# Last step: the order of ScalarE's work on tile 5 and on the short tile

## The diff under test

In the last step, at j = 5 (NT - 2), the evacuation of the short tile (g0 + 6) is issued after `gates_zn` of tile 5, not before it. Every other call stays where it was, on all engines.

```diff
                         gate_r(g0 + j, j, FILLED)
                         if last and j == NT - 2:
                             fill_last(0, psR, r_ready, r_filled)
-                        if j < NT - 1:
+                        if j < (NT - 2 if last else NT - 1):
                             evac(g0 + j + 1, WIDTH[j + 1], psAgg[(j + 1) % 2])
                         if last:
                             gates_zn(g0 + j, j, FILLED, fill_next=(j == NT - 2))
+                            if j == NT - 2:
+                                evac(g0 + j + 1, WIDTH[j + 1], psAgg[(j + 1) % 2])
                         else:
                             rest_and_parts(s, j, FILLED)
```

## The program it belongs to

```python
def step(h, _):
    messages = h[col] @ W_msg.T + b_msg
    agg = jax.ops.segment_sum(messages, row, num_segments=num_nodes)
    gi = agg @ W_ih.T + b_ih
    gh = h @ W_hh.T + b_hh
    i_r, i_z, i_n = jnp.split(gi, 3, axis=-1)
    h_r, h_z, h_n = jnp.split(gh, 3, axis=-1)
    r = jax.nn.sigmoid(i_r + h_r)
    z = jax.nn.sigmoid(i_z + h_z)
    n = jnp.tanh(i_n + r * h_n)
    h_new = (1.0 - z) * n + z * h
    return (h_new, None)
h, _ = jax.lax.scan(step, x, None, length=NUM_STEPS)
...
x = x + h
```

## Where the time went without the edit

| what | value |
|---|---|
| time of the profiled execution | 644.59 us |
| its span | 641.9 us |
| TensorE, VectorE, ScalarE busy over the span | 588.2, 396.8, 222.5 us |
| last matmul of the short tile's aggregation ends | 629.95 |
| tile 5: argument of tanh written (L724) | 628.18 |
| short tile's r, h, i, z products, first start to last end | 630.28 to 631.92 |
| short tile's i sum ends (its group starts 631.03, 0.39 us) | 631.42 |
| ScalarE's short z fill starts (L1046, 0.35 us) | 630.83 |
| tile 5: new h starts (L751, 0.67 us) | 633.70 |
| short tile: tanh 0.38 us from 633.82, new h 0.27 us from | 634.88 |
| tile 5's four transposes, 1.13 us in the chain, from | 634.43 |
| tile 4's four transposes, 0.60 us, from | 628.16 |
| `x` added to tile 5 from | 635.58 |
| granted TensorE clock 633 to 634, 634 to 634.5 | 1.00, 0.76 |

### One profiled run, no edit

How to read it: one execution, slowest core, us unless ns; L and a number is a source line. 1 busy time by engine, 2 the same in 40 slices (tenths; PEclk the granted TensorE clock), 3 DMA queues, 4 the chain that set the end, 5 groups by cost and what they waited for, 6 DMA issues and landing times.

```text
span 641.9 us, 8540 instructions
## 1 busy us (share of the span) xinstructions
PE 588.2 (92%) x3359; PEld 306.5 (48%) x3359; DVE 396.8 (62%) x717; ACT 222.5 (35%) x421; POOL 33.9 (5%) x33
## 2 busy tenths in 40 slices
PE   2277989998899999999989999999999999999994
PEld 1164555565554454444444444445444455444453
DVE  6979999999953785777784333353333344333334
ACT  0597966666646421122231111131111122111121
POOL 2485000000000000000000000000000000000000
PEclk9999999999999999999999999999999999999997
DMA  5149887977880230000022000022000024000111
GB/s 136 40 96 200 131 162 135 154 136 134 143 155 1 49 55 2 0 1 0 2 49 54 0 2 0 1 50 53 0 0 0 0 49 98 25 0 17 32 33 54
DMA packets 124231, 36.07 MB, mean 56 GB/s; under 512 B 115777, under 2 KB 122976, under 8 KB 124194
## 3 DMA queue, kind: packets, MB, share of 16 engines
q1 hardware_dynamic: 123474, 33.94, 28.0%
q0 software_dynamic: 720, 1.61, 0.9%
HBM read 5.28 MB, written 1.60 MB: 11 GB/s over the span
## 4 chain that ended last, share of the span: by engine, by line
PE 68%; DVE 22%; ACT 5%; issue 3%; DMA 1%; DVEq 0%; ACTq 0%
PE ps L1339 40%; DVE adj L659 16%; PE ps L1357 12%; PE ps L1365 2%; ACT adj L968 2%; PE ps L1301 1%; PE ps L1307 1%; PE ps L1303 1%; PE ps L1306 1%; PE ps L1304 1%; PE ps L1300 1%; DVE msgs L801 1%; PE ps L1252 1%; PE ps L1212 1%; DVE work L659 1%
## 5 line engine op out<-in xcount | busy, mean ns | idle before, releaser
L1339 PE MATMUL ps<-adj,msgs 126*128 126x504 f16 (+2 forms) x1400 | 269.0, 352 | 1.4 <-ACT work L1070 1.4
L1339 PEld LDWEIGHTS ps<-adj,msgs 126*128 126x128 f16 (+1 forms) x1400 | 126.7, 98 | 144.8 <-issue 11.5
L659 DVE TENSOR_TENSOR adj<-work,adj 128x3072 f16<-128x3072 f16 (+1 forms) x129 | 138.5, 1158 | 5.3 <-PE ps L1212 5.3
L719 DVE SCALAR_TENSOR_TENSOR work<-ps,cols,work 128x504 f32<-128x504 f32 (+1 forms) x35 | 23.9, 682 | 186.3 <-PE ps L1357 153.3
L1212 PE MATMUL ps<-adj 128*128 128x150 f16 x972 | 80.9, 222 | 20.6 <-DVE adj L659 15.3
L1212 PEld LDWEIGHTS ps<-adj 128*128 128x128 f16 x972 | 63.8, 99 | 63.2 <-DVE adj L659 26.9
L1252 PE MATMUL ps<-adj,msgs 126*128 126x504 f16 x288 | 83.9, 375 | 0.0
L987 ACT ACTIVATE msgs<-ps 128x450 f16<-128x450 f32 x132 | 71.7, 550 | 32.9 <-PE ps L1212 31.1
L1040 ACT ACTIVATE work<-ps,cols 128x504 f32<-128x504 f32 (+1 forms) x34 | 21.8, 641 | 154.8 <-PE ps L1357 141.7
L1357 PE MATMUL ps<-work,WihT 128*128 128x504 f32 (+1 forms) x132 | 59.1, 529 | 0.0
L1070 ACT ACTIVATE work<-ps 128x504 f32<-128x504 f32 (+1 forms) x28 | 15.2, 543 | 122.4 <-PE ps L1339 51.2
(11 more groups left out here) (154 smaller groups left out, 439.8 us busy)
## 6 DMA issues: line engine op xcount, KB each, us to landing
msgs<-in_x_dram SPq DMA_DIRECT2D x6, 252.0 KB
out_dram<-msgs SPq DMA_DIRECT2D x6, 252.0 KB
msgs<-msgs SPq DMA_TRANSPOSE x28, 3.1
adj<-msgs SPq DMA_TRANSPOSE x19, 5.7
adj<-in_L_gnn_W_ih_dram SPq DMA_DIRECT2D x1, 192.0 KB, 3.0
adj<-in_L_gnn_W_hh_dram SPq DMA_DIRECT2D x1, 192.0 KB, 3.2
adj<-in_dst_dram,adj POOLq DMA_INDIRECT x10, 5.8
msgs<-adj SPq DMA_TRANSPOSE x7, 3.8
```

Source lines behind the costliest of these rows:

```text
L659: ins = nc.vector.tensor_tensor(slot[q][:, at:at + rows * width].rearrange("p (t j d) -> p t j d", t=rows, d=2), key.broadcast_to(shape), ...
L719: nc.vector.scalar_tensor_tensor(out=t[:, 0:w], in0=psH[:, 0:w], scalar=bcol[:, 5:6], in1=r[:, 0:w], op0=ALU.add, op1=ALU.mult).then_inc(g ...
L1339: last = nc.tensor.matmul(bank[:, 0:w], msgs[0:ROWS[k], mpart(0, k, part):mpart(0, k, part) + H], adj[0:ROWS[k], k * RS + TW * j:k * RS + ...
```

## Expected

VectorE's wait of 2.36 us for tile 5's tanh was taken to lie on the path to the end. 1.69 us plus part of a clock gain made 2.08 us: 645.45 - 2.08 = 643.37, predicted 643.4 us, range 642.5 to 644.6.

## Measured

The kernel needs nearly the same time, 0.24% less.

The changed kernel takes 643.88 us (643.19 to 644.49, 12 runs) against 645.54 us (644.35 to 646.24, 12 runs) of the kernel before: ratio 0.9976, 95% interval 0.9969 to 0.9983. The gain is 1.66 us by the medians and 0.24% by the ratio, where 2.08 us was forecast (from 645.45 us, the median of the first three runs). The profiled execution took 643.65 us, span 641.2 us.

The account below looks back on a forecast made before the run.

Parts of the forecast that it names:

- Three operations fit into ScalarE's idle time, and the evacuation is hardly delayed: Tile 5's z, fill and tanh run while ScalarE waits 3.93 us; the short tile's evacuation starts only 0.03 us late.
- The danger named, z released late: Tile 5's z sums released late: evacuation slips 1.6 us, the gain is lost, about 646.0 us; chance of slower 0.02.
- The short tile's argument of tanh then waits for the short i sum and gains 1.69 us: VectorE's L719 waits for the short i sum and starts near 631.48, not 633.17: 1.69 us earlier.
- Tile 5's transposes then meet the full clock, worth 0.39 us more: TensorE idles 0.8 us, not 2.50, so tile 5's transposes take 0.60 us, not 1.13; VectorE cannot use all 0.53.
- The stores follow at the same distance: At the kernel's end, the stores move earlier by as much as adding x to tile 5 does: 2.08 us.
- the 0.3% bound: Whole kernel: faster by over 0.3% chance 0.54, within 0.3% 0.44, slower 0.02; expected gain 0.32%.

Follow-up runs that it names:

- the two runs meant to move the branch: Matmuls added behind TensorE's last transpose: two in the kernel before, 645.25 us; twelve in the changed kernel, 644.17 us; both against 645.39 us.

## Looking back

### Why the prediction was right in its main part and too high by a fifth

**What caused the outcome.** The gain comes from tile 5's tanh, done on ScalarE while it had waited 3.93 us for the short tile's sums. VectorE's wait for that tanh fell from 2.36 to 0.60 us, and all that follows it came 1.65 us closer to the short tile's evacuation (the short tile's argument of tanh starts 1.55 us behind it instead of 3.20). The time fell by 1.66 us, from 645.54 to 643.88 us (ratio 0.9976, 0.9969 to 0.9983). With the tanh alone moved ahead, z and its fill left behind the evacuation, the argument of tanh and the last add of x stood at the same distances and the kernel took 643.94 us (ratio 0.9980, 0.9970 to 0.9989), where the whole change took 643.54 us and the kernel before 645.03 us in the same set of runs. With z and the fill alone moved ahead it took 644.54 us (ratio 0.9994, 0.9984 to 1.0003).

**Three operations fit into ScalarE's idle time, and the evacuation is hardly delayed: right.** Forecast was 0.03 us. The sums end at 630.16 and the evacuation starts at 630.19, 0.03 us behind them; before it was 0.02 us (629.95 and 629.97). The danger named, z released late, did not come about: tile 5's z sums end at 628.54 and z starts at 628.58.

**The short tile's argument of tanh then waits for the short i sum and gains 1.69 us: right, measured 1.65 us.** The next limit behind the tanh was named with its size; without it the gain would have been put at the full length of the operations moved.

**Tile 5's transposes then meet the full clock, worth 0.39 us more: the step that failed.** Its first half was right in the trace: TensorE idled 0.93 us in front of the transposes instead of 2.50, the clock was 1.00 instead of 0.50, the transposes took 0.67 us of the chain instead of 1.13, and the last add of x came 2.10 us closer to the evacuation (forecast 2.08). Two things went wrong behind that. First, one trace was taken for the rule: in three traces of the kernel before, the clock at the transposes is 0.50, 1.00 and 0.50, so part of its executions had the full clock already. Second, the time did not follow. With ten matmuls put into TensorE's idle time in the order of before, and the clock at 1.00 in that trace, the last add came 0.46 us earlier and the kernel took 645.79 us against 645.03 us (ratio 1.0009, 0.9999 to 1.0018).

**"The stores follow at the same distance": wrong.** From the last add to the end of the span, the tail, it is 5.6 to 6.0 us in the three traces with a low clock, all in the old order, and 6.8 to 6.9 us in all seven with the full clock and an unchanged VectorE program, in the old order, in the new and with parts of the change. Counted from the evacuation to the end and at equal clock, the change gains 12.59 - 11.01 = 1.58 us; against the low-clock traces it gains 0.9 and 1.15 us. The measured 1.66 us lies near the first, but the kernel before runs in both ways, and single traces do not add up to the timed medians better than to some tenths: with TensorE kept busy (clock 1.00 in its trace) the old order took 645.79 us and the changed kernel 643.54 us in the same set, 2.25 us apart, where their traces say 1.6. The term that was mis-sized is the clock's: put at 0.39 us, it came to nothing in the time where it was tested alone, in the old order.

**What is behind the longer tail stays open.** It is not the clock as such: with the clock at 1.00 and one more VectorE operation that put the last add 0.48 us later, the tail was 5.93 us in the one trace taken. It is not the length of TensorE's work: 2.72 us of matmuls behind the last transpose left it at 6.82. What goes with it in all eleven traces is the order of two events: the issue of the short tile's store, and the start of the 16 KB instruction fetch that goes with TensorE's last branch. Where the store is issued 0.4 to 0.5 us behind the start of that fetch, the tail is 5.6 to 6.0 us (three traces at the low clock and the one with the late add). Where the two are within 0.1 us (six traces) or the store is 0.55 us ahead (the second trace of the changed kernel), it is 6.8 to 6.9 us. So nearness to the fetch is not what lengthens it. That the fetch holds up the store at all is argued, not shown: the two runs meant to move the branch did not move it, and the one that moved the store also moved the two stores apart, shortened the tail in its trace and left the time where the changed kernel's is (643.63 us, ratio 0.9979).

**The range and the bound.** 643.88 us lies inside 642.5 to 644.6. The likelier side of the 0.3% bound was missed: 0.24%, because the clock's part, which alone lifted the forecast over it, did not show in the time.

### What to carry to other kernels

An engine that waits for one input while operations with complete inputs stand behind it (here ScalarE, 3.93 us, with the sums of tile 5's z complete for the last 1.64 us of them) is worth reordering; the gain is the consumer's wait, cut at the next thing the consumer needs, and a run with each operation moved alone tells which one carries it. Do not add a gain from TensorE's clock to such a sum from one trace of a stretch with 2.5 us of idle time: look at the clock there in several (here 0.50, 1.00 and 0.50 in three). And work that comes earlier at the end of a kernel is only worth what the last stores leave of it (here the last add came 2.10 us closer to the evacuation in the first pair of traces, and the tail behind it grew from 5.71 to 6.89 us); measure from the last compute instruction to the end in both orders.

### What the runs showed of the hardware

- The short tile's store (50.5 KB, 101 partitions) moved at 20 to 23 GB/s for 2.4 us, while tile 5's (252 KB, 126 partitions) reached 182 to 243 GB/s. In the trace of the changed kernel 14 packets of 4 bytes stand between 636.15 and 637.45, towards the end of tile 5's store, and one at 640.33, at the end of the short one. Why the short store is the slower of the two was not tested.
- TensorE's branch past the other half of its program is 3.3 to 4.0 us long in eleven traces (3.50 in the changed kernel). In the changed kernel with matmuls behind the transposes its row starts at 633.8, and the rows of the matmuls end at 636.66. A 16 KB packet of the kind "instruction" starts about 1.0 us behind the branch's start in ten of the eleven traces, and 1.6 us behind it in the second trace of the changed kernel.
- The granted clock fell 2.3 and 1.4 us into TensorE's idle time in two traces of the kernel before and 1.0 us into it in that of its variant with matmuls behind the transposes (to 0.50, near 634.3, 633.9 and 633.4), and stood at 1.00 through the same 2.5 us of idle time in a third trace of the kernel before.
- Runs of the kernel before spread more than those of the changed kernel: over 2.4 us (643.87 to 646.29, 31 runs) beside 0.8 us (643.22 to 644.05, 10 runs), and in the first set over 1.9 us beside 1.3 us (12 runs each). The old order with TensorE kept busy (clock 1.00 in its trace) spread over 1.2 us (645.05 to 646.24, 10 runs). That fits a kernel with two ways to run its end against kernels with one; it is not shown run by run.
- The long tail hardly varies: with the span's end read to 0.01 us the stretch from the last add to the end is 6.84 to 6.86 us in the seven traces that have the long one, while in the other four it lies between 5.60 and 5.98 us.
